# An audio tower of nine layers on one core: scan preparation, compact attention and gate rows by DMA

## The chip, the cores and the metric

The kernel runs on one core of one Trainium2 chip. The metric is the device time in microseconds of one execution, given as the median of three runs. Engines are called PE (matrix products), PEld (its weight loads), DVE (vector), ACT (activations), POOL (GpSimd) and SP (whose queue, SPq, issues nearly all DMAs here).

## The reference

2048 tokens of 128 channels (64 sequences of 32 tokens) go through a choice of tokens and then eight residual layers: a two-layer bidirectional state-space model, a mixture of 64 small experts, a second state-space model, a mixture of experts, an attention, a mixture, a gated recurrence, a last mixture. The three layers that change, cut to what is computed:

```python
# state-space model, one direction (u: 2048 x 256); two directions, two layers
xc = silu(causal_conv1d(x, cw, cb))                 # four taps over a sequence
dt_r, Bm, Cm = split(xc @ xpw.T, [8, 24])           # 8 + 16 + 16 columns
dt = softplus(dt_r @ dpw.T + dpb)
y = selective_scan(xc, dt, -exp(A_log), Bm, Cm, Dskip)
out = ((y_forward + y_backward) * silu(z)) @ out_proj.T
# mixture of 64 experts, 8 chosen of each token's scores (grouped top-k, capacity 256)
h = silu(x @ w1[e]) * (x @ w3[e])                   # 128 -> 64
y = sum over e of weight[token, e] * (h @ w2[e])    # 64 -> 128
# attention, 8 heads of 16 channels, inside each sequence of 32 tokens
attn = softmax(Q @ K.T / 4); out = (attn @ V) @ W_o.T
y = layernorm(out + x) * gamma + beta
```

## The kernel before

Everything is written out by hand: each stage is a block with one program per engine, semaphores between them, and a barrier at the end of a stage. An engine does its instructions in the order written, so a wait holds up all that stands behind it on that engine. Tokens stand in 16 tiles of 128 (`TILES`) or 4 groups of 512 (`GROUPS`, `GROUP`).

**Scan preparation**, `mamba_direction` (stages t0x0f, t0x0b, t0x1f, t0x1b; preparation named with a last p, scan with s). SP loads four parameters (L1730). DVE makes diagonal matrices of the taps (L1742, L1744). PE does two taps for each of 8 pieces (L1796, L1797), POOL a third (L1785), DVE the fourth and the sum (L1752, L1756), ACT the silu (L1820). Then PE multiplies by the B, C and dt weights (rows, L1802), ACT copies the 8 dt rows (D8, L1824) and the 96 rows of B and C (BCF, L1825), DVE splits B and C into three bf16 parts in five instructions for each group (`split`, L291 to L295), PE makes the dt product (L1810). Softplus is written as relu(z) + ln(1 + exp(-|z|)) with a correction of the rounding of 1 + e: ACT makes relu, abs and exp (L1833, L1834, L1836), DVE makes U = 1 + e, the rounding error, and takes it from relu (L1765, L1767, L1769), ACT the logarithm (L1840), DVE the sum and the product with XC (L1773, L1774). The scan starts when the whole stage is through. After both directions the output stage (t0x0o, t0x1o) multiplies with WO (L2085); PE waits there for WO and the two norm rows (L2067, L2069).

**Experts of the first mixture** (stages m0r for the gates, m0x for the experts, m0a for turning the result back). A unit is two experts; there are 32, and each token group of 512 is one step, so 128 steps in two halves of 1024 tokens. `route_grouped` makes the scores of all tokens (last product L945), splits them into three bf16 parts (`split_gates`, L275 to L280), and turns them (L870, L881). In a step of `gated_experts` PE spreads the gates of the two experts over the partitions with a selector product (pg, L689), makes pa and pb in three products each (hi and lo parts, L310 to L312); ACT makes silu (L739) and the high part of the gated value (L745), DVE T2 = S*pb (L773), HF = T2*pg (L781) and the low part (L786); PE makes three products into the accumulator. POOL splits each unit's 384 weight columns (L336, L340), SP loads a unit (L332). The last mixture (m3x) has the same steps, but one f32 product from unsplit weights (L699) instead of three.

**Attention**, `attend` (stage t2x), in 16 tiles of 128 tokens. Each of the 8 heads is padded to 128 lanes: PE makes 8 products for Q (L1267), 8 of scores of 128x128 (L1274), of which only the four 32x32 blocks on the diagonal count, 8 transposes (L1280), 8 context products of 16 columns (L1286), a transpose and the output (L1294, L1298). DVE copies four blocks (L1350), takes maximum and difference (L1353, L1355), sum, reciprocal and product (L1359, L1361, L1367). Pieces of several tiles are staggered on each engine, with one buffer of each.

## Time and profile before

| | us |
|---|---|
| median of 3 runs | 3541.78 (3541.46 to 3542.61) |
| profiled execution | 3536.09 |
| its span in the profile | 3534.3 |
| PE, DVE, ACT, POOL busy | 2676.8, 2605.6, 1452.0, 1345.2 |
| granted PE clock, mean | 0.884 |
| four preparations of a scan, from first load to the scan's first load | 57.2, 59.5, 57.3, 58.4 |
| gates ready until the experts' result is added to H (1339.1 to 1687.9) | 348.8 |
| attention, first load to last output (2664.5 to 2807.8) | 143.3 |

Busy shares are means over a chain of stages, each of which ends in a barrier: what an edit is worth has to be read inside its own stage. The profiled execution is 5.7 us below the median, and 1.8 us of it lie outside the span.

### The profile page before, as it was taken

The page shows a single profiled execution, that of the slowest core. Times are in us where ns is not written, and L with a number is a line of the kernel's source. Part 1 is how long each engine was busy: PE and PEld are TensorE (multiplying, and loading weights), DVE is VectorE, ACT ScalarE, POOL GpSimd, SP SyncE. Part 2 cuts the span into 40 slices and gives each one's busy share as a digit, 9 for nine tenths or more (in the row PEclk, how much of TensorE's full clock was granted, in tenths as well). Part 3 has the DMA queues.
Part 4 walks back from the last instruction along what each step waited for, and adds up shares of the span by engine and source line. Part 5 has one row for each costly group of instructions (what it writes and reads, how often), then busy time and mean ns, then how long its engine had stood idle before and what let it go on. Part 6 is the DMA issues. An engine that isn't in the chain of part 4 may idle for free. (4 is left out here: it accounts for less than half of the span.)

```text
span 3534.3 us, 33370 instructions
## 1 busy us (share of the span) xinstructions
PE 2676.8 (76%) x9719; PEld 1618.9 (46%) x9719; DVE 2605.6 (74%) x3856; ACT 1452.0 (41%) x2279; POOL 1345.2 (38%) x864
## 2 busy tenths in 40 slices
PE   0677677667767837999479885699997779868499
PEld 0223233322323325666338464477776657523355
DVE  5599799579979967878375566588875658659477
ACT  0544444254354313444243432477763257420222
POOL 1199499439939922444216142100000010024132
PEclk9799799879979968999689898699998879879699
DMA  4055054034424301110000000000000000000011
GB/s 123 17 125 113 13 132 107 18 57 113 87 54 111 93 13 32 39 38 27 28 6 0 19 6 4 31 25 19 25 1 10 0 30 19 4 12 12 10 36 39
DMA packets 83027, 145.59 MB, mean 41 GB/s; under 512 B 11584, under 2 KB 29968, under 8 KB 82544
## 3 DMA queue, kind: packets, MB, share of 16 engines
q1 hardware_dynamic: 82384, 143.00, 16.5%
q0 software_dynamic: 512, 1.05, 0.1%
q8 instruction: 57, 0.93, 0.1%
q14 instruction: 74, 0.61, 0.1%
HBM read 141.92 MB, written 2.10 MB: 41 GB/s over the span
## 5 line engine op out<-in xcount | busy, mean ns | idle before, releaser
L546 DVE TENSOR_TENSOR m1x_HS<-m1x_R,m1x_HS 128x512 fp32r<-128x512 f32 x256 | 177.1, 692 | 91.4 <-ACT m1x_HS L512 85.3
L1010 POOL TENSOR_TENSOR g_H<-g_H,t2x_GB 128x2048 f32<-128x2048 f32 x1 | 4.5, 4497 | 575.1 <-SPq L978 575.1
L505 ACT ACTIVATE m1x_R<-m1x_ph,m1s_W 128x512 f32<-128x512 f32 x256 | 176.8, 690 | 102.5 <-PE m1x_ph L312 100.8
L1576 POOL TENSOR_TENSOR t3xs_QH<-t3xs_HS,t3xa_Q 128x1536 f32<-128x1536 f32 x16 | 62.1, 3879 | 365.0 <-DVE t3xs_HS L1562 365.0
L1928 PE MATMUL t0x1fs_acc<-t0x1fs_HC,g_ident 128*128 128x512 f32 x256 | 134.6, 658 | 37.9 <-POOL t0x1fs_HC L2009 37.8
L1928 PE MATMUL t0x0fs_acc<-t0x0fs_HC,g_ident 128*128 128x512 f32 x256 | 133.8, 653 | 38.6 <-POOL t0x0fs_HC L2009 38.4
L1928 PE MATMUL t0x1bs_acc<-t0x1bs_HC,g_ident 128*128 128x512 f32 x256 | 131.9, 646 | 36.5 <-POOL t0x1bs_HC L2009 36.4
L1928 PE MATMUL t0x0bs_acc<-t0x0bs_HC,g_ident 128*128 128x512 f32 x256 | 130.8, 641 | 37.5 <-POOL t0x0bs_HC L2009 37.4
L2009 POOL TENSOR_TENSOR t0x0fs_HC<-t0x0fs_HS,t0x0fs_CB 128x1024 f32<-128x1024 f32 x64 | 150.8, 2445 | 4.8 <-DMA t0x0fs_CB<-t0x0f_bc_rows 3.7
L2009 POOL TENSOR_TENSOR t0x0bs_HC<-t0x0bs_HS,t0x0bs_CB 128x1024 f32<-128x1024 f32 x64 | 149.1, 2360 | 8.8 <-DMA t0x0bs_CB<-t0x0b_bc_rows 3.8
L2009 POOL TENSOR_TENSOR t0x1bs_HC<-t0x1bs_HS,t0x1bs_CB 128x1024 f32<-128x1024 f32 x64 | 149.2, 2361 | 8.4 <-DMA t0x1bs_CB<-t0x1b_bc_rows 3.7
L2009 POOL TENSOR_TENSOR t0x1fs_HC<-t0x1fs_HS,t0x1fs_CB 128x1024 f32<-128x1024 f32 x64 | 148.7, 2351 | 4.9 <-DMA t0x1fs_CB<-t0x1f_bc_rows 3.6
L739 ACT ACTIVATE m0x_S<-m0x_pa 128x512 f32<-128x512 f32 x128 | 76.6, 598 | 176.5 <-PE m0x_pa L312 176.5
L336 POOL TENSOR_TENSOR m0s_WR<-m0s_W,m0s_ZERO 128x384 fp32r<-128x384 f32 x64 | 64.7, 1012 | 216.0 <-PE m0x_acc L312 215.8
L773 DVE TENSOR_TENSOR m0x_T<-m0x_S,m0x_pb 128x512 f32<-128x512 f32 x128 | 88.1, 688 | 58.8 <-PE m0x_pb L312 55.0
L546 DVE TENSOR_TENSOR m2x_HS<-m2x_R,m2x_HS 128x512 fp32r<-128x512 f32 x128 | 88.5, 692 | 56.0 <-ACT m2x_HS L512 53.0
L310 PE MATMUL m1x_ph<-m1s_XR,m1s_WR 128*128 128x512 f32 x256 | 114.0, 445 | 0.0
L505 ACT ACTIVATE m2x_R<-m2x_ph,m2s_W 128x512 f32<-128x512 f32 x128 | 88.3, 690 | 51.9 <-PE m2x_ph L312 51.1
L310 PE MATMUL m1x_py<-m1x_HS,m1s_WR 128*128 128x512 f32 x256 | 107.0, 418 | 1.8 <-DVE m1x_HS L546 1.0
L312 PE MATMUL m1x_ph<-m1s_XR,m1s_WR 128*128 128x512 f32 x256 | 102.2, 399 | 0.0
L311 PE MATMUL m1x_ph<-m1s_XR,m1s_WR 128*128 128x512 f32 x256 | 101.9, 398 | 0.0
L786 DVE TENSOR_TENSOR m0x_HS<-m0x_HF,m0x_HS 128x512 fp32r<-128x512 f32 x128 | 101.6, 795 | 0.1
(932 smaller groups left out, 8276.8 us busy)
## 6 DMA issues: line engine op xcount, KB each, us to landing
t0x0fs_CB<-t0x0f_bc_rows SPq DMA_DIRECT2D x32, 512.0 KB, 6.4
t0x0bs_CB<-t0x0b_bc_rows SPq DMA_DIRECT2D x32, 512.0 KB, 6.5
t0x1fs_CB<-t0x1f_bc_rows SPq DMA_DIRECT2D x32, 512.0 KB, 6.4
t0x1bs_CB<-t0x1b_bc_rows SPq DMA_DIRECT2D x32, 512.0 KB, 6.9
m0s_W<-in_L_units SPq DMA_DIRECT2D x64, 192.0 KB, 2.4
m1s_W<-in_L_w SPq DMA_DIRECT2D x16, 514.0 KB, 3.6
m3s_W<-in_L_units SPq DMA_DIRECT2D x32, 193.0 KB, 2.4
t0x0fs_BB<-t0x0f_bc_rows SPq DMA_DIRECT2D x21, 256.0 KB, 3.6
```

The source lines that it names most:

```text
L310: pe.matmul(out, lhsT[0], rhs[0], start=start, stop=False, skip_group_check=True)
L311: pe.matmul(out, lhsT[1], rhs[0], start=False, stop=False, skip_group_check=True)
L312: return pe.matmul(out, lhsT[0], rhs[1], start=False, stop=stop, skip_group_check=True)
L336: pool.tensor_tensor(self.WR[:, j, 0, :], self.W[:, j, 0:self.cut], self.ZERO[:, :], ALU.add).then_inc(self.rounded, 1)
L505: a.activation(R[:, s % 4, :], ph[s % 4][:, :], ACT.Relu, bias=W[:, e % RAW, weights.cut + c:weights.cut + c + 1]).then_inc(relu_ready, 1)
L546: v.tensor_tensor(HS[:, s % 4, 1, :], R[:, s % 4, :], HS[:, s % 4, 0, :].bitcast(F32), ALU.subtract).then_inc(low_made, 1)
L739: nc.scalar.activation(S[:, k % 2, :], pa[k % 2][:, :], ACT.Silu).then_inc(s_ready, 1)
L773: nc.vector.tensor_tensor(T2[:, k % 2, :], S[:, k % 2, :], pb[k % 2][:, :], ALU.mult).then_inc(t2_ready, 1)
L786: nc.vector.tensor_tensor(HS[:, k % 2, 1, :], HF[:, k % 2, :], HS[:, k % 2, 0, :].bitcast(F32), ALU.subtract).then_inc(low_made, 1)
L1576: nc.gpsimd.tensor_tensor(QH[:, j % 2, 0:SPLIT], HS[:, j % 2, 0:SPLIT], Q[:, 0:SPLIT], ALU.mult).then_inc(qh_pool, 1)
L1928: mm = pe.matmul(acc[:, dh, :], ident[:, :], HC[:, m % 3, dh, :], start=False, stop=False, skip_group_check=True)
L2009: nc.gpsimd.tensor_tensor(HC[:, m % 3, :, :], HS[:, m % 5, :, :], rows, ALU.mult).then_inc(hc_made, 1)
```

## The change

**Scan preparation.** The eight parameter tiles of both directions and WO are loaded in the layer's input stage, once per layer. The SKIP diagonals come behind the tap diagonals. `split` takes an engine, and the splits of B and C go to POOL. Rows of group g-1 stand on PE behind the taps of group g. DVE no longer adds error and logarithm to DT; PE does both into PSUM, with a negated identity, and DVE adds the result to DT. The output stage's PE waits for the parameters, not for the norm rows.

```diff
-                    dve.wait_ge(loaded, 64)
+                    dve.wait_ge(params_loaded, PARAMS)
...
-                    for g in range(GROUPS):
-                        dve.wait_ge(rows_read, g + 1)
-                        split(nc, link, parts, BCF[:, g * GROUP:(g + 1) * GROUP], BC[:, g * GROUP:(g + 1) * GROUP])
...
-                        link(v.tensor_tensor(DT[:, dh, c], DT[:, dh, c], DU[:, dh, c], ALU.subtract))
...
-                        link(v.tensor_tensor(DT[:, dh, c], DT[:, dh, c], U[:, dh, c], ALU.add))
+                        dve.wait_ge(dt_summed, n + 1)
+                        v.tensor_tensor(DT[:, dh, c], DT[:, dh, c], z, ALU.add).then_inc(sp_made, 1)
...
+                    link = Chain(pool, split_chain)
+                    for g in range(GROUPS):
+                        pool.wait_ge(rows_read, g + 1)
+                        split(nc.gpsimd, link, parts, BCF[:, g * GROUP:(g + 1) * GROUP], BC[:, g * GROUP:(g + 1) * GROUP])
...
+                    for g in range(GROUPS):
+                        taps(2 * g)
+                        taps(2 * g + 1)
+                        if g:
+                            rows(g - 1)
+                    rows(GROUPS - 1)
...
+                    for n in range(4):
+                        dh, m = 1 - n // 2, n % 2
+                        pe.wait_ge(error_made, n + 1)
+                        for g in (2 * m, 2 * m + 1):
+                            pe.matmul(pp[dh][:, g, :], NEG[:, :], DU[:, dh, g * GROUP:(g + 1) * GROUP],
+                                      start=True, stop=False, skip_group_check=True)
+                    for n in range(4):
+                        dh, m = 1 - n // 2, n % 2
+                        pe.wait_ge(ln_made, n + 1)
...
+                            mm = pe.matmul(pp[dh][:, g, :], ident[:, :], U[:, dh, g * GROUP:(g + 1) * GROUP],
+                                           start=False, stop=True, skip_group_check=True)
```

On DVE, the end of the first preparation (U, DU and DT are 128 x 4096 tiles, BC the split of BCF) reads before:

```order
L1756 TENSOR_TENSOR t0x0fp_U<-t0x0fp_U,t0x0fp_pp 128x512
L291 CAST t0x0f_BC<-t0x0fp_BCF 96x512
L292 TENSOR_TENSOR t0x0fp_rest<-t0x0fp_BCF,t0x0f_BC 96x512
L293 CAST t0x0fp_middle<-t0x0fp_rest 96x512
L294 COPY t0x0f_BC<-t0x0fp_middle 32x512
L295 TENSOR_TENSOR t0x0f_BC<-t0x0fp_rest,t0x0fp_middle 32x512
...
L1765 TENSOR_SCALAR t0x0fp_U<-t0x0f_DU 128x1024
L1767 SCALAR_TENSOR_TENSOR t0x0f_DU<-t0x0fp_U,t0x0f_DU 128x1024
L1769 TENSOR_TENSOR t0x0f_DT<-t0x0f_DT,t0x0f_DU 128x1024
...
L1773 TENSOR_TENSOR t0x0f_DT<-t0x0f_DT,t0x0fp_U 128x1024
L1774 TENSOR_TENSOR t0x0f_DU<-t0x0f_DT,t0x0f_XC 128x1024
```

and now

```order
L1898 TENSOR_TENSOR t0x0fp_U<-t0x0fp_U,t0x0fp_pp 128x512
L1900 TENSOR_SCALAR t0x_AN<-t0x_AN 128x32
L1904 TENSOR_SCALAR t0x0fp_U<-t0x0f_DU 128x1024
L1907 SCALAR_TENSOR_TENSOR t0x0f_DU<-t0x0fp_U,t0x0f_DU 128x1024
...
L1914 TENSOR_TENSOR t0x0f_DT<-t0x0f_DT,t0x0fp_pp 128x1024
L1916 TENSOR_TENSOR t0x0f_DU<-t0x0f_DT,t0x0f_XC 128x1024
```

The twenty split instructions are gone from DVE, and one of three additions per piece of softplus.

**Experts.** Gates stay whole: turned scores go through a DRAM tensor, and two DMAs per unit spread a row of 2048 gates over 64 partitions each (GS, three buffers). `grouped_experts` takes all four token groups of a unit in turn, 32 x 4 = 128 steps; each has six products for pa and pb, and one f32 product (L870 now). There is no selector product and no high and low part of HF. The result is turned and added to H in the same stage. POOL splits 256 columns of a unit, once instead of twice. The 384 KB constant sel2 is not loaded any more.

```diff
+                sp.wait_ge(stored, 16 * GROUPS)
+                for u in range(UNITS):
+                    if u >= GB:
+                        sp.wait_ge(gated, GROUPS * (u - GB + 1))
+                    for e in range(2):
+                        sp.dma_start(GS[64 * e:64 * (e + 1), u % GB, :],
+                                     gate_rows[2 * u + e, :].partition_broadcast(64)).then_inc(g_loaded[u % GB], 16)
+                    if u >= 1 and u + RAW - 1 < UNITS:
+                        sp.wait_ge(summed, GROUPS * u)
+                        weights.load(sp, u + RAW - 1, (u + RAW - 1) % RAW)
...
+                def second(s):
+                    u, g = place(s)
+                    pe.wait_ge(gated, s + 1)
+                    pe.matmul(acc[g][:, :], W[:, u % RAW, 2 * P:3 * P], HF[:, s % 3, :], start=(u == 0),
+                              stop=(u == UNITS - 1), skip_group_check=True).then_inc(summed, 1)
...
+                    v.tensor_tensor(T2[:, s % 2, :], S[:, s % 2, :], pb[s % 2][:, :], ALU.mult).then_inc(t_ready, 1)
...
+                    v.tensor_tensor(HF[:, s % 3, :], T2[:, s % 2, :], GS[:, u % GB, tokens(g)], ALU.mult).then_inc(gated, 1)
```

On SP the change now reads as follows from the gates on (GT_rows are the turned scores, the DRAM tensor is m_gate_rows); before, only the weight loads of L332 stood here:

```order
L969 DMA m0r_wr<-in_L_ffn_gate_w 128x64
L970 DMA m0r_br<-in_L_ffn_gate_b 128x64
L332 DMA m0s_W<-in_L_units 128x384 x4
L975 DMA m_gate_rows<-m0s_GT_rows 64x512 x4
L842 DMA m0x_GS<-m_gate_rows 64x2048 x4
L332 DMA m0s_W<-in_L_units 128x384
L842 DMA m0x_GS<-m_gate_rows 64x2048 x2
```

The last two rows repeat for each unit; a pair of gate rows stands behind the weights of a later unit.

**Attention.** Eight pairs of 256 tokens replace 16 tiles. Q and K come from four 512-column products each. POOL makes KM, the keys masked per head (128 x 2048 for a pair, two buffers), so one product gives 32 queries of a sequence all 8 heads' scores, and lands on a quarter of the output's partitions. Values are made of tokens spread by ACT, masked by DVE, and the context is written transposed, half of the partitions at a time. The loads are eight small ones in place of six.

```diff
+                    keys = KT[:, i * W:(i + 1) * W].unsqueeze(1).broadcast_to([P, NH, W])
+                    nc.gpsimd.tensor_tensor(KM[:, i % 2, :, :], keys, spread(HM[:, :], W), ALU.mult).then_inc(km_made, 1)
...
+                def values(i):
...
+                        pe.wait_ge(vb_made, i)
...
+                def scores(i):
+                    pe.wait_ge(km_made, i + 1)
...
+                            mm = pe.matmul(psc[i % 2][q * L:(q + 1) * L, u * NH:(u + 1) * NH, :],
+                                           QT[:, i * W + u * P + q * L:i * W + u * P + (q + 1) * L],
+                                           KM[:, i % 2, :, c], start=True, stop=True)
...
+                                mm = pe.matmul(pct[h * 64:(h + 1) * 64, u * P + q * L:u * P + (q + 1) * L],
+                                               VB[:, i * 8 + u * 4 + q, h, :],
+                                               PT[:, i % 2, u * 2 + h, q * L:(q + 1) * L], start=True, stop=True)
...
+                staggered([(values, 0), (scores, 0), (turn_probs, 1), (output, 3), (context, 2)])
...
+                staggered([(spread_x, 0), (exps, 1), (turned_probs, 2), (turned_context, 3)])
...
+                staggered([(softmax_first, 0), (values, 0), (softmax_second, 0), (output, 3)])
```

On PE, one turn of the loop before (one tile of 128 tokens) and now (one pair, 256 tokens):

```order
L1267 MATMUL t2x_pq<-g_XT,t2x_WQ 128x128 x8
L1280 MATMUL t2x_ppt<-g_ident,t2x_PB 128x128 x8
L1294 MATMUL t2x_po<-g_ident,t2x_CX 128x128
L1274 MATMUL t2x_psc<-t2x_KT,t2x_QS 128x128 x8
L1298 MATMUL t2x_po<-t2x_WO,t2x_CT 128x128
L1286 MATMUL t2x_pc<-t2x_V,t2x_PT 128x16 x8
```

```order
L1393 MATMUL t2x_pv<-t2x_WV,t2x_XQ 128x128 x8
L1404 MATMUL t2x_psc<-t2x_KM,t2x_QT 32x256 x8
L1414 MATMUL t2x_ppt<-g_ident,t2x_PB 128x128 x4
L1436 MATMUL t2x_po<-t2x_WO,t2x_CT 128x128 x2
L1426 MATMUL t2x_pct<-t2x_PT,t2x_VB 64x32 x16
```

The instructions of a turn are of about the same number, for twice the tokens.

## Rows read from the trace of the kernel before

**Rows 1.** Page, part 1: busy us, share of the span, instructions.
```profile
PE 2676.8 (76%) x9719; PEld 1618.9 (46%) x9719; DVE 2605.6 (74%) x3856; ACT 1452.0 (41%) x2279; POOL 1345.2 (38%) x864
```
**Rows 2.** Stretches: us, busy PE, PEld, DVE, ACT, POOL, PEclk, DMA share, GB/s.
```profile
114.30:171.40 57.10, 31.33 (x64) 12.69 (x64) 44.81 (x63) 29.47 (x35) 12.95 (x16) 0.72 0.03 7
380.40:439.90 59.50, 34.70 (x64) 13.93 (x64) 44.55 (x63) 30.76 (x36) 12.94 (x16) 0.68 0.03 7
...
1351.90:1687.90 336.00, 317.92 (x1300) 216.90 (x1300) 269.57 (x388) 146.92 (x259) 140.34 (x120) 0.99 0.12 36
...
2680.80:2807.80 127.00, 115.19 (x944) 110.37 (x944) 81.65 (x208) 46.10 (x81) 0.00 (x0) 0.95 0.00 0
```
**Rows 3.** Timeline, start of two preparations: start, us, instruction, idle before and its end.
```profile
117.33 0.48 DVE L1742 TENSOR_SCALAR t0x0fp_diag<-g_ident,t0x0f_V 128x128 f32<-128x128 f32 x2 [25.11 <-DMA t0x0f_AN<-in_L_attn_a]
118.78 2.08 PE L1796 MATMUL t0x0fp_pp<-t0x_XI,t0x0fp_diag 128*128 128x512 f32 x2 [5.83 <-DVE t0x0fp_diag L1742]
...
386.11 2.08 PE L1796 MATMUL t0x0bp_pp<-t0x_XI,t0x0bp_diag 128*128 128x512 f32 x2 [6.99 <-DVE t0x0bp_diag L1742]
```
**Rows 4.** Timeline of ACT, end of the first preparation.
```profile
135.00 0.72 ACT L1820 ACTIVATE t0x0f_XC<-t0x0fp_U,t0x0f_V 128x512 f32<-128x512 f32 x1 [0.97 <-DVE t0x0fp_U L1756]
...
143.73 1.10 ACT L1833 ACTIVATE t0x0f_DT<-t0x0fp_pp,t0x0f_V 128x1024 f32<-128x1024 f32 x1
...
157.52 3.90 ACT L1840 ACTIVATE t0x0fp_U<-t0x0fp_U 128x1024 f32<-128x1024 f32 x4
```
**Rows 5.** Timeline of DVE, end of the first preparation.
```profile
148.06 0.69 DVE L1765 TENSOR_SCALAR t0x0fp_U<-t0x0f_DU 128x1024 f32<-128x1024 f32 x1
...
169.94 1.22 DVE L1774 TENSOR_TENSOR t0x0f_DU<-t0x0f_DT,t0x0f_XC 128x1024 f32<-128x1024 f32 x1
```
**Rows 6.** Groups of POOL by line and shape: busy us, mean ns, idle before.
```profile
L340 POOL TENSOR_TENSOR m0s_WR<-m0s_W,m0s_WR 128x384 fp32r<-128x384 f32 x64 | 85.3, 1332 | 5.0
...
L2398 POOL TENSOR_TENSOR t1xft_XD<-t1xft_XK,t1xf_SKIP 128x512 f32<-128x512 f32 x16 | 21.2, 1326 | 38.9 <-ACT t1xft_XK L2464 38.9
...
L1785 POOL TENSOR_SCALAR t0x0fp_U<-t0x_XI,t0x0f_V 128x480 f32<-128x480 f32 x8 | 12.6, 1574 | 0.1
...
L1010 POOL TENSOR_TENSOR g_H<-g_H,t2x_GB 128x2048 f32<-128x2048 f32 x1 | 4.5, 4497 | 575.1 <-SPq L978 575.1
```
**Rows 7.** Timeline, first output stage of the state-space model.
```profile
653.19 4.63 DVE L2076 TENSOR_TENSOR t0x_YS<-t0x_YS,t0x_SZ 128x1024 f32<-128x1024 f32 x4 [5.88 <-PEq L1883]
...
656.99 9.48 PE L2085 MATMUL t0x0o_po<-t0x0o_WO,t0x_YS 128*128 128x128 f32 x64 [5.17 <-DMA t0x0o_GB<-in_L_attn_ln]
```
**Rows 8.** Timeline: gate split of the first mixture (DVE).
```profile
1339.11 0.69 DVE L275 CAST m0r_part<-m0r_scores 128x1024 bf16<-128x1024 f32 x1
```
**Rows 9.** Timeline of PE, one step of the last mixture.
```profile
3421.62 1.02 PE L699 MATMUL m3x_acc<-m3x_HF,m3s_W 128*128 128x512 f32 x2
3422.48 0.38 PE L689 MATMUL m3x_pg<-m3s_gateT,g_sel 96*128 96x512 bf16 x1
...
3424.10 1.02 PE L699 MATMUL m3x_acc<-m3x_HF,m3s_W 128*128 128x512 f32 x2
```
**Rows 10.** A stretch of the first scan, columns as in rows 2.
```profile
190.00:200.00 10.00, 8.13 (x21) 2.80 (x19) 9.93 (x6) 3.89 (x6) 10.00 (x6) 1.00 0.99 165
```
**Rows 11.** Page, part 6: loads, KB each, median us from issue to landing.
```profile
t0x0fs_CB<-t0x0f_bc_rows SPq DMA_DIRECT2D x32, 512.0 KB, 6.4
...
m0s_W<-in_L_units SPq DMA_DIRECT2D x64, 192.0 KB, 2.4
```
**Rows 12.** Timeline of PE in the attention.
```profile
2670.33 6.11 PE L1255 MATMUL t2x_pq<-g_XT,t2x_WK 128*128 128x512 f32 x8 [6.71 <-DMA t2x_GB<-in_L_attn_ln_beta]
...
2699.89 2.03 PE L1267 MATMUL t2x_pq<-g_XT,t2x_WQ 128*128 x16
...
2705.27 1.86 PE L1286 MATMUL t2x_pc<-t2x_V,t2x_PT 128*128 x16
2706.98 2.03 PE L1267 MATMUL t2x_pq<-g_XT,t2x_WQ 128*128 x16
```

More of the change, by code:

```diff
@@ L801, in route_grouped @@
+def route_grouped(nc, name, XT, XR, ident, iota, earlier, w_router, b_router, GT_rows, gate_rows, stored, weights):
     E, NG, K, CAP = 64, 8, 8, 256
@@ L944, in _ @@
                 link(v.tensor_scalar(flat(ahead), flat(ahead), float(CAP), None, ALU.is_lt))
-                link(v.tensor_tensor(flat(scores), flat(scores), flat(ahead), ALU.mult))
-                def blocks(x):
-                    return x[:, :, :].rearrange("p t (b e) -> p t b e", b=2)
-                split_gates(nc, link, blocks(scores), [gates[:, :, :, 32 * i:32 * i + 32] for i in range(3)],
-                            blocks(part16), blocks(work)).then_inc(gates_ready, 1)
+                v.tensor_tensor(flat(scores), flat(scores), flat(ahead), ALU.mult).then_inc(gates_ready, 1)
 def layer_norm(nc, name, Y, N, C, GB, eps, H=None):
@@ L1263, in _ @@
[L1263 to L1274 removed]
+                pe.wait_ge(loaded, 128)
@@ new lines, in _ @@
+                for n in range(2 * GROUPS):
+                    if n >= 2:
+                        pe.wait_ge(kq_read, n - 1)
+                    g = n // 2
+                    pe.matmul(pv[:, n % 2, :], (WK, WQ)[n % 2][:, :], XT[:, g * GROUP:(g + 1) * GROUP],
+                              start=True, stop=True).then_inc(kq_made, 1)
+                def values(i):
+                    if i == 0:
+                        pe.wait_ge(kq_read, 2 * GROUPS)
+                    else:
+                        pe.wait_ge(vb_made, i)
+                    pe.wait_ge(x_spread, i + 1)
+                    for s in range(8):
+                        mm = pe.matmul(pv[:, s // 4, s % 4 * P:(s % 4 + 1) * P],
+                                       XQ[:, i % 2, s, :, :].rearrange("p r l -> p (r l)"), WV[:, :], start=True, stop=True)
+                    mm.then_inc(v_made, 1)
@@ L1300, in _ @@
-                staggered(pe, [(queries, 0), (turn_probs, 2), (turn_context, 3), (scores, 0), (output, 3), (context, 2)])
+                    if i >= 1:
+                        pe.wait_ge(o_read, i)
+                    for u in range(2):
+                        mm = pe.matmul(po[:, u, :], CT[:, i % 2, u * P:(u + 1) * P], WO[:, :], start=True, stop=True)
+                    mm.then_inc(o_made, 1)
+                staggered([(values, 0), (scores, 0), (turn_probs, 1), (output, 3), (context, 2)])
@@ L1370, in output, with values @@
-                def output(i, at):
+                dve.wait_ge(loaded, 128)
+                def values(i):
+                    dve.wait_ge(v_made, i + 1)
+                    mask = LM[:, :].unsqueeze(1).broadcast_to([P, 16, P // 2])
+                    v.tensor_tensor(VB[:, i * 8:(i + 1) * 8, :, :].rearrange("p s h c -> p (s h) c"),
+                                    pv[:, :, :].rearrange("p b (s c) -> p (b s) c", c=P // 2), mask,
+                                    ALU.mult).then_inc(vb_made, 1)
@@ L1728, in _ @@
                 def _(sp):
-                    for tile, src in ((WBCD, w["bcd"]), (WDT, w["dt"]), (V, w["v"]), (AN, w["a"])):
-                        sp.dma_start(tile[:, :, :], src[li, int(back)]).then_inc(loaded, 16)
                     sp.wait_ge(rows_read, GROUPS)
@@ L1791, in _, with taps @@
                     to, frm = reach(1, back)
-                    for m in range(2 * GROUPS):
+                    def taps(m):
                         g, dh = m // 2, m % 2
@@ L1798, in _, with rows @@
                                   skip_group_check=True).then_inc(conv_made, 1)
-                    for g in range(GROUPS):
+                    def rows(g):
                         pe.wait_ge(xc_made, 2 * g + 2)
@@ L2030, in _ @@
                         sp.dma_start(WI[:, :, :], w["in"][li]).then_inc(loaded, 16)
+                        for d in range(2):
+                            for tile, src in zip(params[d], ("bcd", "dt", "v", "a")):
+                                sp.dma_start(tile[:, :, :], w[src][li, d]).then_inc(params_loaded, 16)
+                        sp.dma_start(WO[:, :, :], w["out"][li]).then_inc(params_loaded, 16)
                     @block.tensor
```

449 lines of the change are left out of this document (264 added, 185 removed).

## The prediction

> **What bounds the kernel now.** Part 1 of the page comes first: PE is busy for 76% of the span, DVE for 74% [rows 1], so no engine alone bounds it. The view by stretches [rows 2] then shows a different limit in each stage that the change touches. In the scan preparation (57.1 and 59.5 us, four times) PE is busy for 31 to 35 us of it, DVE for 45: a chain through several engines. Among the experts PE is busy for 318 of 336 us at a granted clock of 0.99, in the attention for 115 of 127 at 0.95: these two are bound by PE, and fewer or cheaper products shorten them directly. The timelines give the prices. All sums below are against the profiled execution, 3536.1 us; the median of the runs is 5.7 higher, so the sum is added to 3541.8. About 0.2% (7 us) is what a measurement of this kernel can tell from no change.
>
> **Scan preparation.** *Start.* The first load is issued at 114.3, the taps start at 118.78; backward 380.4 and 386.11 [rows 2, 3]. DVE begins its diagonals at 117.33 when the last load has come, and PE follows 1.45 later. With the parameters long there, four diagonals (1.2) are left: the taps start 3.3 and 4.5 earlier. *Inside.* I count from the first tap (T0). Now the last silu ends at 135.00 + 0.72, T0+16.9; relu begins at 143.73, T0+24.9; the logarithms end at 157.52 + 3.90, T0+42.6; four pairs of DVE additions and products (2.45 each) end at 169.94 + 1.22 = 171.16, T0+52.4 [rows 4, 5]. The change puts rows of two groups, four products of 0.85, ahead of the last tap: silu ends at T0+20.3. Relu begins 8.0 after it now; four pauses in which ACT waits for PE's rows, about 0.4 each, go out of that, since the rows are made earlier: relu starts at T0+26.8. From there to the end of the logarithms ACT takes 17.7 as now, T0+44.5. Freeing DVE of the splits and of eight additions (9.8 us) earns nothing there, since ACT's passes are the chain. What is new behind it: the last exp ends at T0+39.3, the rounding error 2 later, two products with the negated identity (1.7) and two with the identity (1.7) follow, so DVE can begin its last four pairs at T0+45 and ends at T0+54.8. That is 2.4 later than now. Forward the stage gains 3.3 - 2.4 = 0.9, backward 2.1; for both layers **-6 us**. If PE, idle for a shorter time, did not start its first product so slowly (2.08 for 512 columns, [rows 3], against 0.86 in [rows 9]), each stage could gain up to 1.7 more: the good end is -13.
>
> *Cover.* The splits lie beside this chain only if POOL is through by T0+54.8. It can begin at T0+21.6. A group is two two-input and three one-input passes over 512 columns or fewer. Bounds: two-input 1.33 by L2398 [rows 6] where nothing else runs, or 1.332 for 384 columns where DVE works beside (L340), 1.77 for 512; one-input between half of 1.33 and 1.67 (L1785, 480 columns in 1.574). A group is then 4.6 to 8.6 us, four are 18 to 34, so POOL ends between T0+40 and T0+56. I take the middle, T0+48: hidden, price nothing. Without the cover it is a rival below.
>
> The Trainium skill (GPSIMD Engine Reference, Specifications) says that GpSimd's SBUF interface is shared with VectorE instructions that read two SBUF inputs, which speaks against moving the splits beside DVE's rounding errors. By the clean rows the splits cost nothing; by that rule every pass is dearer, and the time is that of the rival on the splits, 3463. L340's higher price per column agrees with the rule; no row shows the splits themselves on POOL.
>
> **Output stages.** DVE's first quarter is ready at 653.19 + 1.16 = 654.35, but PE begins at 656.99, when the norm rows have come [rows 7]. PE is busy from there to the end, so it all moves by 2.6, in two layers **-5**. The norm rows are needed only later, by the norm. The constant sel2 that is no longer loaded: **-1** at the start, between 0 and 2.
>
> **Experts.** In the last mixture a step of the same form, with one f32 product, takes 3424.10 - 3421.62 = 2.48; the f32 product 0.86 of it, and seven others 1.62, 0.231 each [rows 9]. The new step has six of those: 2.245. Now it is 336/128 = 2.625 [rows 2]. DVE has two passes a step (0.7 each, a little over half of the 1.22 for twice the columns in [rows 5]) in place of three, ACT one, so PE binds: 128 steps at 2.245, less what is done while the gates are awaited, 283 us. *Ahead of it.* From the end of the scores, 1339.1 [rows 8], three splits and half of the turning go (until 1351.9 now). New: turning and copies to 1343.8, the store (2.4 by the nearest load, 6.4 at most) and the first gate rows (6.4, [rows 11]), so the first gated product is due at about 1353.5, 1357.5 at worst. Then 1353.5 + 283.2 + 2 for copy, transposes and addition = 1638.7, against 1687.9, where the result is now in H: **-49**. *Cover.* Behind SP's wait for the sum of unit u-1 stand 192 KB of weights and 1 MB of gates for unit u+1. They have until that unit's first gate, about 9.5 us, and a stream of 1.245 MB per 8.98 us asks for 139 GB/s. The scan's loads of the same kind run at 165 GB/s with the engines 0.99 busy [rows 10]: enough, by a fifth. POOL splits 256 columns of 28 units, 1.8 us at L340's rate, against 9.
>
> **Attention.** *Start.* Eight issues in place of six make it 1 us later, 2671.3. Eight 512-column products: the first four take 6.11 [rows 12] at the low clock, four more 3.4; with a copy, the values begin at 2681.6, about where Q begins now. *Turn.* Now a tile takes 2706.98 - 2699.89 = 7.09, sixteen 113. For a pair: values, 8 products of 128 columns as Q now, 1.9. Scores: 8 of 256 columns, each half of the f32 0.86 [rows 9], 3.4, if they run one after another. Then PE has transposes, output and 16 context products, while DVE has maximum and difference (1.4), and the masking of values (1.25, as 1.22 for 1024 columns in [rows 5]) on which the next values wait: 2.9 with a hop. The context product is 1.71/8 = 0.214 now, with 16 columns and 128-wide weights; with 64-wide weights I bound it by 0.107 (half, if the weights set it) and 0.214, so 1.7 to 3.4 for sixteen; I take 2.4, as nothing shows more of it. Transposes 0.45 and output 0.46 make PE's side 3.3. A turn is 1.9 + 3.4 + 3.3 = 8.6. Behind values and scores of a next pair stand only PE's own work, so DVE's wait is hidden. *Sum.* 2681.6 + 7 x 8.6 + 1.9 + 3.4 + 10.5 (softmax, transposes, context, output of the last pair) + 2 for a low clock at the end = 2759.6, against 2807.8: **-48**, between -41 and -52 by the context's bounds. POOL's mask is one pass of 4.5 per pair (L1010, [rows 6]), hidden while a turn is longer than that. If the turn fell to 5.7 it would still be.
>
> **Sum.** -6 - 5 - 1 - 49 - 48 = -109: 3427 on the profiled execution, **3433** on the median.
>
> **Rivals.**
> *Scores on quarters of the array overlap.* The eight score products write four different quarters of the output's partitions with 32-wide weights. For it: nothing in them needs the same columns. Against: the trace has no pair of products on different quarters, and all f32 products of 512 columns there take the same 0.86. If four run at once, 3.4 becomes 0.9, DVE's 2.9 sets the rest, a turn is 5.7: 7 x 2.9 and 3.6 in the last pair less, 24, so 3409. The Trainium skill (TensorEngine Tiling, Theoretical Speedup) says that weights of up to 32 columns can run four at a time in a tiled array; no row here shows it.
> *Splits bind the preparation.* For it: at 1.77 and with one-input passes a third dearer too (2.2), a group is 10.2, four end at T0+62.3, 7.5 after the other chain; it decides from 8.3 us a group. Four times that is 30: 3463. Against: DVE is mostly idle while POOL works, since it has lost its own splits.
> *Gate rows a little late.* At 125 GB/s a unit takes 9.96 us, 1 more, thirty times: 3463. For it: all gates of a unit are read from two rows of 8 KB. Against: the 165 above, shared by rows read 128 times.
> *Slower.* The same stream bounds the experts altogether. Its place is the wait of DVE for GS at each unit's first step; its price 1.245 MB over the rate, less 8.98, 31 times. All of the 109 us is gone from 12.5 us a unit, at 100 GB/s; at 90 GB/s a unit takes 13.8, +150, and the time is 3583. For it: the 165 came with the engines 0.99 busy, so the margin is small, and a landing takes 6.4 for half a unit's rows. Against: 100 would be 40% below a rate that was reached.
> *The change does not do what it says* would be a preparation that gains nothing (0 instead of -6) and an attention turn bound by context at its dearer end: 3446, within the forecast's own range.
>
> **Chances.** Forecast 0.50 (its own range 3420 to 3447, from the bounds of the preparation and the context); overlapping scores 0.26; splits bind 0.11; gates a little late 0.10; slower 0.03. The range 3396 to 3464 takes in the overlap with the good end of the preparation (3409 - 7, and a few for the context) and both rivals at 3463. Faster by over 0.2%: 0.96; within: 0.01; slower: 0.03.
>
> **What would show it.** The taps' first instruction 1.2 us after a preparation starts; the last DVE product about T0+55, with POOL's last split before it, the wrong way round if splits bind. Expert steps of 2.245 with PE never waiting for a gated value, and no DVE idle time put down to GS. Attention turns of 8.6; 5.7 or so, with scores starting closer than 0.43 apart, if they overlap. A time above 3464 would mean gates from DRAM that do not keep up; one below 3396, overlap of the context too.

## The result and the profile after

The changed kernel takes 3410.78 us (median of 4 runs, 3409.66 to 3415.41) against 3542.2 for the kernel before on the same chip: a ratio of 0.9631, 95% interval 0.9614 to 0.9648, 131 us less. The forecast was 3433 with a range of 3396 to 3464; the time is nearly that of the rival in which the scores overlap, 3409. Profiled execution against profiled execution it is 3536.1 and 3409.7, 126 less; of that difference the stages account for nearly all:

| stage, us | before | after | change | predicted |
|---|---|---|---|---|
| preparations of a scan, four together | 232.3 | 225.5 | -7 | -6 |
| output stages, two together | 27.9 | 22.1 | -6 | -5 |
| start, up to the first layer's projection | 96.4 | 94.5 | -2 | -1 |
| gates ready to result in H | 348.8 | 303.7 | -45 | -49 |
| attention, first load to last output | 143.3 | 77.0 | -66 | -48 |

Part 1 of the page of the changed kernel, as [rows 1], shows that PE is no emptier as a share (77%), because both its work and the span shrank:

```profile
PE 2640.4 (77%) x9179; PEld 1542.8 (45%) x9179; DVE 2409.6 (71%) x3476; ACT 1356.1 (40%) x2101; POOL 1359.5 (40%) x888
```

The view by stretches, with the columns of [rows 2] (two preparations, the experts' products, the attention):

```profile
111.20:166.80 55.60, 46.74 (x96) 18.68 (x96) 34.17 (x40) 29.46 (x35) 34.03 (x36) 0.90 0.02 5
376.30:433.40 57.10, 48.38 (x96) 19.40 (x96) 34.16 (x40) 30.62 (x36) 34.05 (x36) 0.87 0.02 5
...
1339.30:1624.80 285.50, 284.92 (x1005) 190.08 (x1006) 163.12 (x253) 76.06 (x128) 45.02 (x56) 0.99 0.57 132
2605.00:2682.30 77.30, 57.29 (x592) 41.51 (x592) 35.41 (x56) 25.43 (x42) 28.79 (x8) 0.83 0.02 7
```

In the preparations DVE's 45 us fell to 34, and POOL's 13 rose to 34, but the stage is only 1.6 and 2.4 shorter in these two, and 0.1 and 3.0 in the other two. The stage did not wait for most of the work that left DVE; what it did wait for is tested below. The experts' products fill PE completely (284.9 of 285.5). The attention is no longer full of PE work: 57 of 77, at a granted clock of 0.83 instead of 0.95.

The timeline of PE in one turn of the attention, which answers to [rows 12]:

```profile
2643.53 2.05 PE L1393 MATMUL t2x_pv<-t2x_WV,t2x_XQ 128*128 128x128 f32 x16 [1.04 <-DVE t2x_VB L1485]
2645.51 1.07 PE L1404 MATMUL t2x_psc<-t2x_KM,t2x_QT 128*32 128x256 f32 x16
2646.51 0.66 PE L1414 MATMUL t2x_ppt<-g_ident,t2x_PB 128*128 128x128 f32 x4
2647.00 0.61 PE L1436 MATMUL t2x_po<-t2x_WO,t2x_CT 128*128 128x128 f32 x4
2647.54 1.12 PE L1426 MATMUL t2x_pct<-t2x_PT,t2x_VB 128*64 128x32 f32 x32
2649.25 2.05 PE L1393 MATMUL t2x_pv<-t2x_WV,t2x_XQ 128*128 128x128 f32 x16 [0.58 <-DVE t2x_VB L1485]
```

The eight score products take 1.0 (2645.51 to 2646.51), not 3.4; sixteen context products 1.1, not 2.4; a turn is 2649.25 - 2643.53 = 5.72, and ends in a wait for DVE's mask (VB). The start of the experts and one of their steps:

```profile
1326.41 3.04 SPq L975 DMA_DIRECT2D m_gate_rows<-m0s_GT_rows  x4
...
1331.26 2.55 SPq L842 DMA_DIRECT2D m0x_GS<-m_gate_rows  x4
...
1338.54 0.69 DVE L914 TENSOR_TENSOR m0x_HF<-m0x_T,m0x_GS 128x512 f32<-128x512 f32 x1 [3.24 <-DMA m0x_GS<-m_gate_rows]
1339.28 0.30 PEld L870 LDWEIGHTS m0x_acc<-m0x_HF,m0s_W 128*128 128x128 f32 x2 [3.82 <-DVE m0x_HF L914]
...
1619.57 1.02 PE L870 MATMUL m0x_acc<-m0x_HF,m0s_W 128*128 128x512 f32 x2
...
1621.81 1.02 PE L870 MATMUL m0x_acc<-m0x_HF,m0s_W 128*128 128x512 f32 x2
```

A step is 2.24, as forecast. The 3.24 at the start is the only time DVE waits for a gate row in the whole stage. In the preparation, DVE, one line of PE, and POOL at the end of the first one (as [rows 5]):

```profile
147.94 2.06 DVE L1907 SCALAR_TENSOR_TENSOR t0x0f_DU<-t0x0fp_U,t0x0f_DU 128x1024 f32<-128x1024 f32 x1
...
151.05 2.06 DVE L1907 SCALAR_TENSOR_TENSOR t0x0f_DU<-t0x0fp_U,t0x0f_DU 128x1024 f32<-128x1024 f32 x1
153.16 1.99 PE L1970 MATMUL t0x0fp_pp<-t0x0f_DU,t0x0fp_NEG 128*128 128x512 f32 x4 [1.13 <-DVE t0x0f_DU L1907]
...
156.90 1.22 DVE L1914 TENSOR_TENSOR t0x0f_DT<-t0x0f_DT,t0x0fp_pp 128x1024 f32<-128x1024 f32 x1 [3.79 <-PE t0x0fp_pp L1976]
```
```profile
137.20 0.61 POOL L291 CAST t0x0f_BC<-t0x0fp_BCF 96x512 bf16<-96x512 f32 x1
...
148.98 1.49 POOL L291 CAST t0x0f_BC<-t0x0fp_BCF 96x512 bf16<-96x512 f32 x1
...
154.32 1.15 POOL L295 TENSOR_TENSOR t0x0f_BC<-t0x0fp_rest,t0x0fp_middle 32x512 bf16<-32x512 f32 x1
```

POOL is through at 155.5, eleven us before DVE's last product ends at 166.6: the splits end inside the chain. But POOL's cast goes from 0.61 to 1.49 and DVE's rounding error from 1.23 to 2.06 while both work. The last rounding error is on the chain, since PE's last negated products wait for it (153.16), so there the 0.83 does not hide.

### The profile page after: what moved, and what is told of

Its sections match the earlier page's. It is cut to its first block and busy times, and to the rows that moved or that the text cites. A ratio compares the mean times of both kernels' runs of the same rounds, so it can differ in the third digit from the quotient of the medians.

```text
span 3407.8 us, 30418 instructions
## 1 busy us (share of the span) xinstructions
PE 2640.4 (77%) x9179; PEld 1542.8 (45%) x9179; DVE 2409.6 (71%) x3476; ACT 1356.1 (40%) x2101; POOL 1359.5 (40%) x888
## 5 line engine op out<-in xcount | busy, mean ns | idle before, releaser
L1374 POOL TENSOR_TENSOR t2x_KM<-t2x_KT,t2x_HM 128x2048 f32<-128x2048 f32 x8 | 28.8, 3604 | 458.4 <-ACT t2x_KT L1447 440.1
L870 PE MATMUL m0x_acc<-m0x_HF,m0s_W 128*128 128x512 f32 x256 | 131.3, 594 | 4.0 <-DVE m0x_HF L914 4.0
L336 POOL TENSOR_TENSOR m0s_WR<-m0s_W,m0s_ZERO 128x256 fp32r<-128x256 f32 x32 | 27.6, 862 | 258.5 <-DMA m0s_W<-in_L_units 258.3
L546 DVE TENSOR_TENSOR m2x_HS<-m2x_R,m2x_HS 128x512 fp32r<-128x512 f32 x128 | 88.5, 692 | 55.7 <-ACT m2x_HS L512 52.7
L310 PE MATMUL m1x_ph<-m1s_XR,m1s_WR 128*128 128x512 f32 x256 | 114.2, 446 | 0.0
L310 PE MATMUL m0x_pa<-m0s_XR,m0s_WR 128*128 128x512 f32 x128 | 102.1, 798 | 1.8 <-PEq L966 1.8
L311 PE MATMUL m1x_ph<-m1s_XR,m1s_WR 128*128 128x512 f32 x256 | 102.1, 399 | 0.0
```

Source lines behind the costliest of these rows:

```text
L310: pe.matmul(out, lhsT[0], rhs[0], start=start, stop=False, skip_group_check=True)
L311: pe.matmul(out, lhsT[1], rhs[0], start=False, stop=False, skip_group_check=True)
L336: pool.tensor_tensor(self.WR[:, j, 0, :], self.W[:, j, 0:self.cut], self.ZERO[:, :], ALU.add).then_inc(self.rounded, 1)
L546: v.tensor_tensor(HS[:, s % 4, 1, :], R[:, s % 4, :], HS[:, s % 4, 0, :].bitcast(F32), ALU.subtract).then_inc(low_made, 1)
L870: pe.matmul(acc[g][:, :], W[:, u % RAW, 2 * P:3 * P], HF[:, s % 3, :], start=(u == 0), stop=(u == UNITS - 1), skip_group_check=True).then_ ...
L1374: nc.gpsimd.tensor_tensor(KM[:, i % 2, :, :], keys, spread(HM[:, :], W), ALU.mult).then_inc(km_made, 1)
```

## The experiments

All are edits of the changed kernel. Times of one kernel differ by 1 to 18 us between its runs here, and the kernel before took 3543.9, 3537.1 and 3546.9 in the three batches of runs, so ratios to it are compared, not times. Against the changed kernel's 0.9631 [0.9614, 0.9648] only two intervals stand clear, that of the preparation undone and that of the three orders together. Where an edit is worth less, its own stage in the trace decides.

**Do the scores overlap, or are narrow weights just cheap?** Two runs. The first changes only the order of the products:

```diff
-                    for u in range(2):
-                        for q in range(QUADS):
+                    for q in range(QUADS):
+                        for u in range(2):
...
-                    for u in range(2):
-                        for q in range(QUADS):
-                            for h in range(2):
+                    for h in range(2):
+                        for u in range(2):
+                            for q in range(QUADS):
```

> The attention writes its eight score products of a pair in another order: both products of a quarter of the output's partitions one behind the other (before: four different quarters in turn), and all eight context products of one half ahead of the eight of the other half. Nothing else changes. Theory (products overlap because they use different columns of the array): the eight scores, 1.0 us in the changed kernel, take about 2 us, since two of the same quarter can't overlap, and the sixteen context products, 1.05 us, take 1.7 or more; a turn of the loop goes from 5.7 to 6.8 or so, the time from 3411 to 3419 to 3425. Rival (narrow weights make a product cheap whatever stands beside it): scores stay at 1.0, context at 1.05, the time at 3411.

Measured 3420.76 (3415.49 to 3426.85), ratio 0.9646 [0.9628, 0.9663]. The timeline of PE:

```profile
2661.17 1.09 PE L1404 MATMUL t2x_psc<-t2x_KM,t2x_QT 128*32 128x256 f32 x16
...
2663.23 1.85 PE L1426 MATMUL t2x_pct<-t2x_PT,t2x_VB 128*64 128x32 f32 x32
```

Half of the theory held: sixteen context products went from 1.1 to 1.8 when eight of the same half stand together. The scores did not move (1.0), against the expectation: two products of one quarter in a row cost nothing. Its attention is only 1.6 us longer (142.6 against 141.0, measured as below), so most of the 10 us in the time is not the edit's. That left both explanations of the scores open, so the second run puts all eight on one quarter, with as many products of the same shape:

```diff
-                            mm = pe.matmul(psc[i % 2][q * L:(q + 1) * L, u * NH:(u + 1) * NH, :],
+                            mm = pe.matmul(psc[i % 2][0:L, u * NH:(u + 1) * NH, :],
```

> All eight score products of a pair write the same quarter of the output's partitions; the other three quarters hold what two full products put there once at the start, so three quarters of the scores are left out. Same number and shape of products. Theory (the products of different quarters run beside one another, so many at once that the order within a pair didn't matter in the run before): with one quarter they run one after another, eight take about 3.4 us instead of 1.0, a turn goes from 5.7 to about 8.1, the time to about 3430 or more. Rival (a product of f32 with 32-wide weights takes a quarter of the time of a 128-wide one wherever it writes): still 1.0 us, the time about 3412.

Measured 3424.79 in one run, a ratio of 0.9682 to the kernel before. The timeline of PE:

```profile
2661.14 3.64 PE L1406 MATMUL t2x_psc<-t2x_KM,t2x_QT 128*32 128x256 f32 x16
2664.71 0.66 PE L1416 MATMUL t2x_ppt<-g_ident,t2x_PB 128*128 128x128 f32 x4
...
2669.41 3.64 PE L1406 MATMUL t2x_psc<-t2x_KM,t2x_QT 128*32 128x256 f32 x16
```

Eight now take 3.57, the 3.4 of the forecast's serial price, and a turn 8.27, against 8.6 forecast for the serial case. So the shape is not cheap by itself: the products of different quarters run beside one another. The trace has two PE instructions for each of the eight f32 products, and their starts also explain the run before. The view by stretches, a quarter of a us from the first score instruction on (us, busy PE with the count of instructions that start, PEclk, DMA share, GB/s), for the changed kernel, the other order and the one quarter:

```profile
2651.20:2651.45 0.25, 0.22 (x4) 1.00 0.00 0
```
```profile
2661.15:2661.40 0.25, 0.23 (x4) 1.00 0.00 0
```
```profile
2661.12:2661.37 0.25, 0.23 (x1) 1.00 0.00 0
```

The sixteen instructions of a pair start in four bunches of four in the changed kernel, about 0.22 apart. They do so in the other order too, although there the program gives each quarter's four in a row. On one quarter they start one by one, 0.216 apart, also at the ninth, which writes other columns of the output, so they do not wait only because they write the same place again. The reading that fits all three: each quarter works through its own four while the other three quarters work beside it, whatever the order in which the program names them.

From the first transposition of the attention's normalised tokens to the next mixture's first product this run takes 160.0 us, the changed kernel 141.0; of the 19, some 2 are the two full products at the start. The rest is what overlap of the scores is worth.

**What sets the turn of 5.72?** DVE's order is changed by one line:

```diff
-                staggered([(softmax_first, 0), (values, 0), (softmax_second, 0), (output, 3)])
+                staggered([(values, 0), (softmax_first, 0), (softmax_second, 0), (output, 3)])
```

> In the attention DVE masks the values of a pair ahead of the pair's maximum and difference, not behind them. Theory (the next values wait for the mask, and the mask stands behind two passes that need the scores, so a turn of 5.7 is set by DVE's order and not by PE's 5.1 of work): the idle time of PE before the values goes, a turn is 5.1 to 5.3, the attention 4 to 8 us shorter, the time 3403 to 3408. Rival (DVE's own 4.7 of work and its waits set the turn in any order): unchanged, 3411.

Measured 3405.21 (3400.75 to 3406.61), ratio 0.9623 [0.9604, 0.9642]. The view of waits of PE in the attention, changed kernel and this run (what waited for what, us, times, longest):

```profile
PE t2x_pv L1393 <- DVE t2x_VB L1485: 8.2, 7, 2.7
```
```profile
PE t2x_pv L1393 <- DVE t2x_VB L1485: 0.9, 2, 0.5
```

The wait for the mask fell from 8.2 to 0.9 and a turn to 5.09 (2658.10 to 2663.19 in its timeline), which is PE's own work; from the normalisation to the next mixture it takes 132.4 instead of 141.0. DVE's order set the turn, not DVE's amount of work. Most of the 8.6 is not the 0.63 of a steady turn. The first three turns took 5.77, 7.25 and 7.33 in the changed kernel, and the longest waits for the mask stand at the end of the first and of the second:

```profile
2628.95 2.71 PE L1393 MATMUL t2x_pv<-t2x_WV,t2x_XQ 128*128 128x128 f32 x16 [2.74 <-DVE t2x_VB L1485]
...
2636.20 3.10 PE L1393 MATMUL t2x_pv<-t2x_WV,t2x_XQ 128*128 128x128 f32 x16 [2.05 <-DVE t2x_VB L1485]
```

In the two turns that follow these waits the granted clock is 0.76 and 0.77; with the mask first it is 1.00 in all turns. Together the first three take 20.4 in the changed kernel and 13.9 with the mask first, the other four 22.9 and 20.5.

**What did the preparation gain, and from which part?** First the whole of it undone (both functions of the state-space layer as before; the shared loads too):

> The changed kernel with the scan preparation, the output stage and the parameter loads as before; attention, experts and the missing constant stay. Theory (the stage lengths in the two traces add up, since every stage ends in a barrier): the preparations and output stages gave 12 us, so 3423. Rival (what they show is the granted clock of a better moment, or is paid back in the scans): 3411 to 3415.

Measured 3428.3 (3426.5 to 3432.86), ratio 0.9675 [0.9658, 0.9693], 16 us above the changed kernel by the ratios, 18 by the times; the intervals do not overlap. The stages in the two traces give the same 16: the preparations take 234.6 against 225.5, the output stages 29.1 against 22.1. The gain of both together is real and stays in the total; it is somewhat more than the 12 expected. Then the splits alone go back to DVE:

```diff
-                    for g in range(GROUPS):
-                        pool.wait_ge(rows_read, g + 1)
-                        split(nc.gpsimd, link, parts, BCF[:, g * GROUP:(g + 1) * GROUP], BC[:, g * GROUP:(g + 1) * GROUP])
...
+                    for g in range(GROUPS):
+                        dve.wait_ge(rows_read, g + 1)
+                        split(nc.vector, link, parts, BCF[:, g * GROUP:(g + 1) * GROUP], BC[:, g * GROUP:(g + 1) * GROUP])
```

> The changed kernel with the twenty split instructions of B and C back on DVE, ahead of the rounding errors; all else as changed. Theory (DVE idles there until ACT's first exponential, and ACT sets the pace of the errors; so the move to POOL earned nothing): a preparation stays within 1 us, the time between 3407 and 3415. Rival (the move to POOL is what shortened the preparation): four times up to 10 us more, 3420 to 3450.

Measured 3413.66 (3412.71 to 3415.94), ratio 0.9633 [0.9617, 0.9649], no difference. From first tap to scan the four preparations take 55.0, 53.4, 56.3 and 56.2, mean 55.2, against 54.2, 55.7, 55.9 and 54.2, mean 55.0. Its DVE timeline shows why:

```profile
146.80 0.69 DVE L1906 TENSOR_SCALAR t0x0fp_U<-t0x0f_DU 128x1024 f32<-128x1024 f32 x1
147.53 1.23 DVE L1909 SCALAR_TENSOR_TENSOR t0x0f_DU<-t0x0fp_U,t0x0f_DU 128x1024 f32<-128x1024 f32 x1
...
153.53 0.69 DVE L1906 TENSOR_SCALAR t0x0fp_U<-t0x0f_DU 128x1024 f32<-128x1024 f32 x1 [1.05 <-ACT t0x0f_DU L2001]
```

DVE begins the errors late, but alone they take 1.23 again, and by the last piece it waits for ACT. The move to POOL earned nothing. Like for like it cost 0.8 in a preparation, the slower last error: where PE's first product ran at full rate it is 53.4 here against 54.2, at half rate 55.0 against 55.7 and 55.9. The equal mean comes from the last two preparations here, in which DVE waits 5.2 behind the last error in place of 3.79, for products that ran slower on PE. Then the additions alone go back to DVE:

```diff
+                        dve.wait_ge(error_made, n + 1)
+                        link(v.tensor_tensor(DT[:, dh, c], DT[:, dh, c], DU[:, dh, c], ALU.subtract))
...
-                        v.tensor_tensor(DT[:, dh, c], DT[:, dh, c], z, ALU.add).then_inc(sp_made, 1)
+                        v.tensor_tensor(DT[:, dh, c], DT[:, dh, c], U[:, dh, c], ALU.add).then_inc(sp_made, 1)
```

> The changed kernel with both softplus additions back on DVE; no products with the negated identity or the identity; splits stay on POOL. Theory (the four products with the negated identity stand ahead of the first with the identity on PE, and make DVE wait until 156.9 for its last pairs): without them DVE begins its last pairs at about 155, a preparation is up to 2 us shorter, the time 3403 to 3411; where POOL's splits slow the additions, up to 3415. Rival (the sums on PE are what earned the gain): each preparation 4 us longer or more, 3427 or more.

Measured 3423.71 (3418.32 to 3428.72), ratio 0.9664 [0.9644, 0.9683]. The preparations take 56.8, 56.8, 58.2 and 56.8, 2.2 more than in the changed kernel, 9 us together (the ratio alone is not clear of the changed kernel's). The theory that PE's queue cost more than the additions was wrong: beside POOL's splits DVE's passes over two tiles take 2.06, so three per piece no longer keep up with ACT. Its DVE timeline:

```profile
142.36 1.05 DVE L1904 TENSOR_SCALAR t0x0fp_U<-t0x0f_DU 128x1024 f32<-128x1024 f32 x1 [2.03 <-ACT t0x0f_DU L1991]
143.44 1.51 DVE L1907 SCALAR_TENSOR_TENSOR t0x0f_DU<-t0x0fp_U,t0x0f_DU 128x1024 f32<-128x1024 f32 x1
144.99 2.06 DVE L1910 TENSOR_TENSOR t0x0f_DT<-t0x0f_DT,t0x0f_DU 128x1024 f32<-128x1024 f32 x1
```

So with the splits on POOL the sums must leave DVE; that the sums on PE would gain with the splits on DVE was not tried.

**Is ACT the chain of the preparation?** The row copies move between the silus:

```diff
-                    for g in range(GROUPS):
-                        act.wait_ge(bcd_made, g + 1)
...
+                        if g:
+                            copy_rows(g - 1)
+                    copy_rows(GROUPS - 1)
```

> In the preparation ACT makes the dt, B and C copies of group g-1 right behind the two silus of group g; only the last group's pair stays behind the last silu. Theory (the eight copies behind the last silu are on the chain that ACT sets): six copies, 3.7 us, leave that chain in each of the four preparations; each is 3 to 4 shorter, the time about 3397. Rival (the chain is not ACT's, or the copies delay the silus as much): 3408 to 3413.

Measured 3403.37 (3402.99 to 3404.02), ratio 0.9621 [0.9604, 0.9639]. The preparations take 51.7, 53.5, 53.5 and 53.4, mean 53.0: 2.0 each, not 3.7. ACT's chain is the right one, but the edit takes four copies off it and not six: those of the third group also stand behind the last silu, as its timeline shows (the first line is the last silu), and two pauses in which ACT waits for PE return, 0.20 and 0.64:

```profile
130.78 0.72 ACT L1993 ACTIVATE t0x0f_XC<-t0x0fp_U,t0x_V 128x512 f32<-128x512 f32 x1 [0.97 <-DVE t0x0fp_U L1898]
131.71 0.59 ACT L1987 ACTIVATE t0x0fp_D<-t0x0fp_pp 8x512 f32<-8x512 f32 x1 [0.20 <-PE t0x0fp_pp L1949]
132.32 0.59 ACT L1988 ACTIVATE t0x0fp_BCF<-t0x0fp_pp 96x512 f32<-96x512 f32 x1
133.56 0.59 ACT L1987 ACTIVATE t0x0fp_D<-t0x0fp_pp 8x512 f32<-8x512 f32 x1 [0.64 <-PE t0x0fp_pp L1949]
134.18 0.59 ACT L1988 ACTIVATE t0x0fp_BCF<-t0x0fp_pp 96x512 f32<-96x512 f32 x1
```

Four copies are 2.5 and the pauses 0.84, so relu begins 1.7 earlier in this preparation. POOL's splits also end earlier, and the last rounding error takes 1.23 again, 0.83 less: together the 2.5 between 54.2 and 51.7.

**Does PE's order of the softplus products matter?** The first identity products stand ahead of the last negated ones:

```diff
+                    for n in range(3):
+                        less_error(n)
+                    plus_log(0)
+                    less_error(3)
+                    for n in range(1, 4):
+                        plus_log(n)
```

> On PE the identity products of the first piece of softplus stand ahead of the negated identity's products of the last piece. Theory (DVE's last four pairs wait for PE until all four errors and the first logarithm are through, 156.9 where the first logarithm is there at 152.6): they begin about 2.3 sooner in each preparation, the time 3401 to 3404. Rival (DVE's pairs wait for a later logarithm anyway): 3409 to 3413.

Measured 3413.32 (3407.89 to 3416.12), ratio 0.9644 [0.9624, 0.9665]: no gain in the time; the preparations, 56.1, 53.1, 53.1 and 54.6, are 0.8 shorter in the mean, not 2.3, and the unedited preparation has means from 54.6 to 55.4 in five runs, so 54.2 is just below. DVE's first pair does start after one wait of 1.6, but then waits 0.95 for the second. Taken as nothing.

**How near was the gate stream to its limit?** Gate rows are loaded twice, the second time into a tile that nobody reads:

```diff
+                        if u >= GB:
+                            sp.dma_start(GS2[64 * e:64 * (e + 1), u % GB, :],
+                                         gate_rows[2 * u + e, :].partition_broadcast(64)).then_inc(g_again[u % GB], 16)
```

> Every pair of gate rows from the fourth unit on is loaded twice, the second time into a tile that nobody reads; 2.29 MB for each unit in place of 1.245 MB. The result is the same. Theory (rows spread from DRAM come at about 165 to 180 GB/s, as in the scan, and the single load hides by a fifth): a unit takes 12.5 to 14 us instead of 9, DVE waits for GS at the first step of a unit, and the time rises by 100 to 145, to 3510 to 3555. Rival (the rate in the scan is set by something else and rows of 8 KB come at 250 GB/s or more): a unit stays near 9 us, the time at 3411 to 3420.

Measured 3500.61 in one run, a ratio of 0.9869: 84 more than the changed kernel by the ratios, 90 by the times, and less than the 100 to 145 expected. The same stretch of the experts, changed kernel and this run (columns as in [rows 2]):

```profile
1400.00:1600.00 200.00, 200.00 (x714) 133.96 (x713) 114.80 (x179) 53.22 (x89) 35.51 (x44) 1.00 0.60 140
```
```profile
1400.00:1600.00 200.00, 166.04 (x536) 107.69 (x535) 88.45 (x134) 40.04 (x67) 28.04 (x33) 0.92 0.90 191
```

The stream reaches 191 GB/s with the DMA engines 0.90 busy; a unit takes 2.29 MB/191 GB/s = 12.0 us, and DVE waits for GS. The single stream of 140 GB/s has a margin of at least a third, and the mechanism of the slower rival exists, but its point lies well beyond this kernel.

**The three orders together** (mask first, copies between, products sooner):

> The changed kernel with the three orders of the runs before together: mask ahead of the maximum, copies between the silus, first identity products ahead of the last negated ones. Theory (stages add up): 5.6 from the attention, 7 from the copies, 3 to 8 from the products, so 3390 to 3396. Rival (the products gain nothing, as the time of the run alone seemed to say): 3397 to 3400.

Measured 3397.75 (3390.14 to 3408.65), ratio 0.9582 [0.9563, 0.9601] to the kernel before, which took 3546.94 in these runs. Against the changed kernel's 0.9631 that is half a per cent less, so it is the fastest version here. The time alone does not choose between theory and rival: 3397.75 is the rival's, but 0.9582 of the first runs' 3542.2 would be 3394. The stage does: the preparations take 51.4, 52.7, 53.2 and 52.8, mean 52.5, half a us below those of the copies alone: the products add next to nothing.

## Why the prediction was right where it was, and wrong where it was not

*Direction, bound and the independence of the stages:* right. The table's stages add up to 126, the difference of the profiled executions; nothing was paid back elsewhere.

*Attention, -48:* mis-sized, -66. The term that was mis-sized is the scores' 3.4 "if they run one after another": they take 1.0, and the context's 2.4 is 1.1, because products that write different quarters or halves of the partitions run beside one another (3.57 on one quarter, 1.8 with one half at a time). The forecast gave this a chance of 0.26 for want of a row, and its own turn of 5.7 for that case, set by DVE's mask, was measured as 5.72. The Trainium skill's sentence of up to four (TensorEngine Tiling (Array Packing), Theoretical Speedup) agrees with the four starts at a time, and with 3.57 against 1.0. POOL's mask takes 3.60, not 4.5. Two parts went the other way: the second and third turn take 7.25 and 7.33, behind waits of 2.7 and 2.05 for the mask and at a granted clock of 0.76 and 0.77, and the last pair takes 16.2 from its values to the end, where 14.2 follow from the sum with overlap.

That the rival's time, 3409, is 2 us from the result is in part luck. By its sum the attention would have taken about 71, and it took 77.0; the experts gained 4 less than forecast, preparations, output stages and start 3 more. That makes about 3410 for the profiled execution in place of 3403, and the 5.7 by which the median stood above the profiled execution before is 1.1 in the changed kernel.

*Experts, -49:* -45. The step (2.245 forecast, 2.24 measured), the wait for the first gates (first gated product 14.6 after the scores, 14.4 forecast) and the cover of the gate stream held. The 3.24 of DVE idle time put down to GS is the wait at the start, which the 14.4 holds; the prediction's sign of no such time was too strict. What was left out is small: the step behind that wait takes 3.84 in place of 2.245 at a granted clock of 0.58, PE waits 0.58 for the last gated value, copy, turning and addition at the end take 2.95 instead of 2, and the start is 0.24 later. That is 3.4 of the 4; the rest was not located.

*Preparation, -6:* -7, in the main for the reasons given. The taps start 3.1 to 4.3 earlier (3.3 and 4.5 forecast), and from the first tap on a preparation takes 1.8 more in the mean (55.0 against 53.2; 2.4 forecast). Where the first product ran at half rate, the second and third preparation, the forecast's path came out to within 0.7: the last silu ends at T0+20.25, relu begins at T0+26.6, the logarithms end at T0+44.3, DVE's last pairs begin at T0+45.7 and end at T0+55.4. In the other two all of it is about 1.5 earlier, which is the good end that the prediction allowed for. That ACT no longer waits for PE's rows held: relu begins 7.1 after the last silu began, against 8.7. The eight additions that leave DVE are four (4.9 us), since DVE still adds PE's sum; the forecast's time does not rest on them.

POOL ends at T0+42.8, inside the bounds of T0+40 to T0+56. The Trainium skill's rule on the shared interface (GPSIMD Engine Reference, Specifications) is borne out by 0.61 to 1.49 on POOL and 1.23 to 2.06 on DVE. Most of it stays hidden, because the pace of the errors comes from ACT, every 3.1 us. The last error's 0.83 does not, so the prediction's "price nothing" for the splits is wrong by that much in each preparation; and a third pass on DVE beside them costs 2.2.

*Output stages and start, -6:* -8; the output stages as argued, by the earlier weights. That the start's 2 come from the missing 384 KB was not tested by itself.

## What to carry to other kernels

Before pricing a product with few output rows, look where its neighbours write: f32 products on different quarters of the partitions took 1.0 us for eight, on the same quarter 3.57. When work leaves an engine, ask first whether that engine ends the stage: the splits that left DVE gained nothing, and one slowed pass at the end of the chain cost 0.8, while two changes of mere order gave about 8 us each by their stages, in the attention and in the four preparations. The additions had to leave DVE only because the splits ran beside them on POOL; the additions on PE with the splits on DVE were not tried. A stream that hides needs its rate measured, not its size: doubling it showed a rate of 191 GB/s and so a margin of at least a third.

## What the runs showed of the hardware that was not expected

Score instructions of a quarter that the program gives four in a row did not slow the eight products (1.0 in either order, four instructions starting at a time), while eight context products on one half of the partitions in a row did slow the sixteen (1.1 to 1.8). GpSimd and VectorE slow each other in both directions: a cast of 96x512 by a factor of 2.4 (0.61 to 1.49), a pass over two 128x1024 tiles by 1.7 (1.23 to 2.06). The keys' mask, whose second operand is one value per head spread over 256 columns, took 3.60 for 128x2048 where the pass of [rows 6] over 128x2048, which adds one row of 128 values repeated for each tile, takes 4.50; why, no run shows. The first product of a preparation starts at the full or the half rate from one preparation to the next of one run: the granted clock in its first 1.8 us is 1.00, 0.50, 0.54 and 1.00 in the changed kernel, after 2.7 us without PE work each time. From T0 to the scan these take 54.2, 55.7, 55.9 and 54.2, and the difference is there when the last silu ends (T0+18.8 or T0+20.25).
